# Nineteen of 33 down products as single fp32 matmuls on unsplit operands

## The edit

The 14 pairs whose low part GpSimd made (`SPLIT_PAIRS`) keep their three fp32r matmuls. The other 18 pairs and the shared expert now feed `prod` and an unsplit fp32 copy of the weights (`dn`) to one fp32 matmul; no `ph` and no `pl` is made for them. VectorE makes no high or low part of a product any more. `prod` gets seven buffers, `ph` and `pl` keep four, counted over the split pairs only. A buffer of `prod` is freed by the low part (split) or by the down product itself (whole). At the start, the down weights of the split pairs come in two pieces that are split; those of the others land in place in two pieces, one issued ahead of piece 3 and one ahead of piece 5. The slots of all steps are unchanged.

```diff
-DEPTH = 4
+DEPTH, PARTS = 7, 4
+SPLIT_PAIRS = [3, 4, 7, 9, 11, 19, 20, 23, 24, 25, 26, 27, 28, 29]
...
-        dn_hi, dn_lo = sb("dn_hi", [P, NP + 1, D], F32R), sb("dn_lo", [P, NP + 1, D], F32R)
+        NS = len(SPLIT_PAIRS)
+        WHOLE_PAIRS = [p for p in range(NP + 1) if p not in SPLIT_PAIRS]
+        dn_hi, dn_lo = sb("dn_hi", [P, NS, D], F32R), sb("dn_lo", [P, NS, D], F32R)
+        dn = sb("dn", [P, len(WHOLE_PAIRS), D])
...
+        def after_use(eng, b, p):
+
+            q = p - DEPTH if p >= DEPTH else max(q for q in range(NQ) if (q - p) % DEPTH == 0)
+            done, k = (low_ready, SPLIT_PAIRS.index(q)) if q in SPLIT_PAIRS else (down_done, q)
             if p >= DEPTH:
-                wait_low(eng, b, p - DEPTH)
+                done.wait(eng, b, k)
             else:
...
+                done.wait_previous(eng, b, k)
...
+        SPLITS = [up_quarter(0), up_quarter(1), up_quarter(2), down_half(0), up_quarter(3), down_half(1)]
+        UP_PIECE, DOWN_PIECE = [0, 1, 2, 4], [3, 5]
+        POOL_SPLITS = [5]
...
             for n, (src, hi, lo) in enumerate(SPLITS):
+                if n in (3, 5):
+                    land_whole(n // 4)
                 sp.dma_start(land[n], src).then_inc(s_piece[n], 16)
...
             def experts(b, mixer):
                 for p in range(NQ + 1):
-                    if p - 1 in POOL_LOWS:
-                        take_low(pool, b, p - 1)
+                    if p - 1 in SPLIT_PAIRS:
+                        low(b, p - 1)
...
-                    if p and p - 1 not in DVE_HIGHS:
+                    if p - 1 in SPLIT_PAIRS:
                         high(b, p - 1)
...
-                after_low(dve, b, p)
+                after_use(dve, b, p)
                 dve.tensor_tensor(prod[:, p % DEPTH, :], bank[U_BANK[p % len(U_BANK)]][:, :], cwb[:, i % BLOCKS, p % 2, :],
                                   ALU.mult)\
                     .then_inc(prod_ready.sem, 1)
-
-            def parts(b, p):
-
-                if p in DVE_HIGHS:
...
-                if p not in POOL_LOWS:
-                    take_low(dve, b, p)
...
                     if p:
                         weigh(b, p)
-                        parts(b, p - 1)
...
-                parts(b, NP - 1)
-                parts(b, NP)
...
+                if p in SPLIT_PAIRS:
+                    k = SPLIT_PAIRS.index(p)
+                    if b == 0 and k % (NS // 2) == 0:
+                        wait_split(pe, DOWN_PIECE[k // (NS // 2)])
+                    high_ready.wait(pe, b, k)
+                    low_ready.wait(pe, b, k)
+                    mm3(bank[Y_BANK][:, :], dn_hi[:, k, :], dn_lo[:, k, :], ph[:, k % PARTS, :], pl[:, k % PARTS, :],
+                        start=(p == 0), stop=(p == NP)).then_inc(down_done.sem, 1)
+                else:
+                    k = WHOLE_PAIRS.index(p)
...
+                    (prod_ready if p < NP else u_read).wait(pe, b, p)
+                    n = P if p < NP else F
+                    pe.matmul(bank[Y_BANK][:, :], dn[0:n, k, :], prod[0:n, p % DEPTH, :],
+                              start=(p == 0), stop=(p == NP)).then_inc(down_done.sem, 1)
```

More of the change, by code:

```diff
@@ L140, in build @@
         state, state_d = sb("state", [P, J - 1, DI]), sb("state_d", [N, J - 2, DI])
-        spare, prod = sb("spare", [P, 2, T]), sb("prod", [P, DEPTH, T])
-        ph, pl = sb("ph", [P, DEPTH, T], F32R), sb("pl", [P, DEPTH, T], F32R)
+        prod = sb("prod", [P, DEPTH, T])
+        ph, pl = sb("ph", [P, PARTS, T], F32R), sb("pl", [P, PARTS, T], F32R)
         gate_t = sb("gate_t", [P, T])
-        landing = sb("landing", [P, 4, NP // 4 * P])
+        landing = sb("landing", [P, 3, NP // 4 * P])
         x_res = sb("x_res", [P, J, D])
@@ L224, in build @@
         ws_up_landed, ws_down_landed, w_proj_landed = sem("ws_up_landed"), sem("ws_down_landed"), sem("w_proj_landed")
-        s_piece = [sem(f"expert_weights_{i}_landed") for i in range(8)]
+        s_piece = [sem(f"split_weights_{i}_landed") for i in range(6)]
+        s_whole = [sem(f"whole_down_weights_{i}_landed") for i in range(2)]
         s_const = sem("constants_made")
@@ L266, in build @@
         prod_ready = signal("weighted_hidden_ready", NP)
[L268 to L278, removed]
+        high_ready = signal("high_part_ready", NS)
+        low_ready = signal("low_part_ready", NS)
         down_done = signal("down_product_done", NQ)
@@ L301, in build @@
         CONSTANTS = 10
-        HIGHS_LATER, LOWS_LATER, LAST_UP_LOW = [2, 4, 6], [7, 11, 16], 8
+        HIGHS_LATER, LOWS_LATER, LAST_UP_LOW = [2], [7], 8
         def merge(*parts):
@@ L338, in after, with after_parts_use @@
                 signal_.wait_previous(eng, b)
[L340 to L345, removed]
+        def after_use(eng, b, p):
+            q = p - DEPTH if p >= DEPTH else max(q for q in range(NQ) if (q - p) % DEPTH == 0)
+            done, k = (low_ready, SPLIT_PAIRS.index(q)) if q in SPLIT_PAIRS else (down_done, q)
             if p >= DEPTH:
-                wait_low(eng, b, p - DEPTH)
+                done.wait(eng, b, k)
             else:
[L350 to L364, removed]
+                done.wait_previous(eng, b, k)
+        def after_parts_use(eng, b, k):
+            if k >= PARTS:
+                down_done.wait(eng, b, SPLIT_PAIRS[k - PARTS])
+            else:
+                down_done.wait_previous(eng, b, SPLIT_PAIRS[max(m for m in range(NS) if (m - k) % PARTS == 0)])
         def first(b):
@@ L378, in build @@
         QUARTER = NP // 4
-        land = [prod[:, 0:2, :].rearrange("p a t -> p (a t)"), spare[:, 0:2, :].rearrange("p a t -> p (a t)"),
-                xc[:, :, :].rearrange("p g t -> p (g t)"), decay[:, 0:2, :, :].rearrange("p j h t -> p (j h t)"),
-                landing[:, 0, :], landing[:, 1, :], landing[:, 2, :], landing[:, 3, :]]
+        land = [prod[:, 0:2, :].rearrange("p a t -> p (a t)"), landing[:, 0, :],
+                xc[:, :, :].rearrange("p g t -> p (g t)"),
+                decay[:, 0:2, :, :].rearrange("p j h t -> p (j h t)")[:, 0:NS // 2 * D],
+                landing[:, 1, :], landing[:, 2, 0:NS // 2 * D]]
@@ L384, in build, with up_quarter @@
         land_proj = mix[:, :, :, :].rearrange("p a h t -> p (a h t)")[:, 0:WP]
-        land_su, land_sd = gate_t[:, 0:F], gate_t[0:F, P:P + D]
-        def quarter(dram, hi, lo, q):
+        land_su = gate_t[:, 0:F]
+        def up_quarter(q):
             pairs = slice(q * QUARTER, (q + 1) * QUARTER)
-            return (dram[:, q * QUARTER * P:(q + 1) * QUARTER * P], hi[:, pairs, :].rearrange("p a t -> p (a t)"),
-                    lo[:, pairs, :].rearrange("p a t -> p (a t)"))
-        UP, DOWN = (w_up, up_hi, up_lo), (w_down, dn_hi, dn_lo)
@@ L394, in build, with down_half @@
[L394 to L397, removed]
+            return (w_up[:, q * QUARTER * P:(q + 1) * QUARTER * P], up_hi[:, pairs, :].rearrange("p a t -> p (a t)"),
+                    up_lo[:, pairs, :].rearrange("p a t -> p (a t)"))
+        def down_half(i):
+            pairs = slice(i * NS // 2, (i + 1) * NS // 2)
+            columns = slice((NP - NS + i * NS // 2) * D, (NP - NS + (i + 1) * NS // 2) * D)
+            return (w_down[:, columns], dn_hi[:, pairs, :].rearrange("p a t -> p (a t)"),
+                    dn_lo[:, pairs, :].rearrange("p a t -> p (a t)"))
@@ L399, in split_low @@
+        SPLITS = [up_quarter(0), up_quarter(1), up_quarter(2), down_half(0), up_quarter(3), down_half(1)]
+        UP_PIECE, DOWN_PIECE = [0, 1, 2, 4], [3, 5]
+        POOL_SPLITS = [5]
+        HALF_WHOLE = (NP - NS) // 2
         def split_low(eng, n):
             src, hi, lo = SPLITS[n]
-            eng.wait_ge(s_split_hi, 3 + n + 1)
+            eng.wait_ge(s_split_hi, 2 + n + 1)
             eng.tensor_tensor(lo, land[n], hi.bitcast(F32), ALU.subtract)\
@@ L409, in wait_split @@
             else:
-                eng.wait_ge(s_split_lo, 3 + n + 1)
+                eng.wait_ge(s_split_lo, 2 + n + 1)
         @block.sync
@@ L466, in _, with land_whole @@
             sp.dma_start(land_proj, w_proj).then_inc(w_proj_landed, 16)
+            def land_whole(i):
+                pairs = slice(i * HALF_WHOLE, (i + 1) * HALF_WHOLE)
+                sp.dma_start(dn[:, pairs, :].rearrange("p a t -> p (a t)"),
+                             w_down[:, i * HALF_WHOLE * D:(i + 1) * HALF_WHOLE * D]).then_inc(s_whole[i], 16)
             for n, (src, hi, lo) in enumerate(SPLITS):
+                if n in (3, 5):
+                    land_whole(n // 4)
                 sp.dma_start(land[n], src).then_inc(s_piece[n], 16)
@@ L478, in _ @@
             for s in (var_ready, rstd_ready, xw_ready, mix_ready, yg_ready, rs_ready, stated_ready,
-                      spread_ready, low_ready["pool"]):
+                      spread_ready, low_ready):
                 s.start(pool)
@@ L565, in add_residual, with low @@
                     .then_inc(fin_step.sem, 1)
+            def low(b, p):
+                k = SPLIT_PAIRS.index(p)
```

(52 more changed lines are left out.)

## The program it belongs to

```python
# x is the normed input; E = 64 experts, D = 128, F = 64; cw holds the 8 chosen weights of a token
shared = jax.nn.silu(xf @ Ws_up) @ Ws_down
h = jax.nn.silu(jnp.einsum('td,edf->etf', xf, W_up))
y = jnp.einsum('etf,efd->etd', h, W_down)
routed = jnp.einsum('etd,te->td', y, cw)
ffn = shared + routed
...
x = x + s * silu(ffn)
```

## The kernel as it stood

| | |
|---|---|
| time, median of 3 runs | 648.02 us (642.98 to 648.03) |
| the profiled execution | 650.87 us, span 649.1 us |
| TensorE matmuls (PE) | 564.5 us busy, 87% of the span |
| TensorE weight loads (PEld) | 441.9 us, 68% |
| VectorE (DVE) | 518.9 us, 80% |
| ScalarE (ACT) | 444.3 us, 68% |
| GpSimd (POOL) | 400.5 us, 62% |
| granted TensorE clock, mean | 0.957 |
| chain that ended last | PE 33%, DVE 23%, issue 16%, ACT 16%, POOL 5% |

### Profiler output for the unedited kernel

The page is one execution under the profiler, slowest core; times in us unless marked ns, Lnnn a source line. Parts: engine busy times, 40 slices in busy tenths (PEclk is TensorE's granted clock), DMA queues, the critical chain, the costliest instruction groups (busy, mean ns, idle before and its releaser), DMA issues.

```text
span 649.1 us, 9860 instructions
## 1 busy us (share of the span) xinstructions
PE 564.5 (87%) x2600; PEld 441.9 (68%) x2600; DVE 518.9 (80%) x1081; ACT 444.3 (68%) x871; POOL 400.5 (62%) x393
## 2 busy tenths in 40 slices
PE   2378889889998999889999899889998899988996
PEld 2256676667865777668767677658776688666884
DVE  4659968689688986889688996898878896878864
ACT  4568558585687758586686866688486856858654
POOL 2137846467467765668565765777556675647674
PEclk9977999779999999989999899999999799987999
DMA  7152221443216431433415432254314432144330
GB/s 288 66 193 99 111 102 42 162 132 136 107 43 209 151 142 66 162 106 131 147 33 192 157 123 105 67 172 160 115 65 171 128 133 98 38 166 130 134 126 16
DMA packets 35413, 79.90 MB, mean 123 GB/s; under 512 B 3296, under 2 KB 17824, under 8 KB 35360
## 3 DMA queue, kind: packets, MB, share of 16 engines
q1 hardware_dynamic: 34704, 79.05, 34.6%
q10 hardware_dynamic: 656, 0.24, 0.1%
HBM read 76.13 MB, written 3.15 MB: 122 GB/s over the span
## 4 chain that ended last, share of the span: by engine, by line
PE 33%; DVE 23%; issue 16%; ACT 16%; POOL 5%; DMA 3%; DVEq 1%; ACTq 1%; POOLq 0%; SPq 0%
PE bank L1044 9%; PE bank L1046 8%; PE bank L1045 8%; DVE prod L973 6%; DVE pl L363 4%; ACT bank L702 4%; ACT ph L717 3%; POOL pl L363 2%; DVE x_tok L789 2%; ACT L702 2%; PE bank L1147 2%; POOL spread_lo L513 2%; ACT L626 1%; PE bank L1131 1%; DMA cwb<-cw_rows 1%
## 5 line engine op out<-in xcount | busy, mean ns | idle before, releaser
L973 DVE TENSOR_TENSOR prod<-bank,cwb 128x512 f32<-128x512 f32 x256 | 172.5, 681 | 61.0 <-ACT bank L702 53.2
L717 ACT ACTIVATE ph<-prod 128x512 fp32r<-128x512 f32 (+1 forms) x256 | 159.8, 624 | 69.3 <-DVE prod L973 49.2
L363 POOL TENSOR_TENSOR pl<-prod,ph 128x512 fp32r<-128x512 f32 x112 | 153.4, 1377 | 78.1 <-ACT ph L717 50.9
L702 ACT ACTIVATE bank<-bank 128x512 f32<-128x512 f32 x256 | 150.1, 587 | 9.2 <-PE bank L1046 8.7
L363 DVE TENSOR_TENSOR pl<-prod,ph 128x512 fp32r<-128x512 f32 (+1 forms) x152 | 131.2, 867 | 4.3 <-ACT ph L717 2.6
L1044 PE MATMUL bank<-pl,dn_hi 128*128 128x512 f32 (+1 forms) x264 | 108.8, 412 | 24.6 <-POOL pl L363 14.5
L1044 PE MATMUL bank<-xl,up_hi 128*128 128x512 f32 (+1 forms) x264 | 117.3, 444 | 14.6 <-DVE prod L973 14.6
L1046 PE MATMUL bank<-xh,up_hi 128*128 128x512 f32 (+1 forms) x264 | 108.3, 410 | 0.0
L1045 PE MATMUL bank<-xh,up_lo 128*128 128x512 f32 (+1 forms) x264 | 107.8, 408 | 0.0
L1045 PE MATMUL bank<-ph,dn_lo 128*128 128x512 f32 (+1 forms) x264 | 105.7, 400 | 0.0
L1046 PE MATMUL bank<-ph,dn_hi 128*128 128x512 f32 (+1 forms) x264 | 105.4, 399 | 0.0
(11 more groups left out here) (144 smaller groups left out, 888.2 us busy)
## 6 DMA issues: line engine op xcount, KB each, us to landing
cwb<-cw_rows SPq DMA_DIRECT2D x128, 512.0 KB, 4.2
x_tok<-x SPq DMA_DIRECT2D x8, 256.0 KB, 2.7
x_res<-x SPq DMA_DIRECT2D x8, 256.0 KB, 2.7
out<-S SPq DMA_DIRECT2D x8, 256.0 KB, 4.5
landing<-w_down SPq DMA_DIRECT2D x3, 512.0 KB, 11.1
cw_rows<-cws SPq DMA_DIRECT2D x16, 64.0 KB, 2.1
prod<-w_up SPq DMA_DIRECT2D x1, 512.0 KB, 6.3
spare<-w_up SPq DMA_DIRECT2D x1, 512.0 KB, 7.2
```

The source lines that it names most:

```text
L363: eng.tensor_tensor(pl[0:n, p % DEPTH, :], prod[0:n, p % DEPTH, :], ph[0:n, p % DEPTH, :].bitcast(F32), ALU.subtract).then_inc(low_ready[l ...
L702: act.activation(hid[:, :], hid[:, :], ACT.Silu).then_inc(u_read.sem, 1)
L717: act.activation(ph[0:n, p % DEPTH, :], prod[0:n, p % DEPTH, :], ACT.Copy).then_inc(high_ready["act"].sem, 1)
L973: dve.tensor_tensor(prod[:, p % DEPTH, :], bank[U_BANK[p % len(U_BANK)]][:, :], cwb[:, i % BLOCKS, p % 2, :], ALU.mult)\
```

## Expected

TensorE was taken to bound the middle of each sequence, and waits for ScalarE, VectorE and GpSimd the turn between sequences. 648 - 32 given back + 23 added = 639 us, range 617 to 660 us.

## On the chip

New time over old: 0.9747, so faster.

| | before | after |
|---|---|---|
| time, median of 4 runs | 646.7 us (642.98 to 648.03) | 629.66 us (628.96 to 630.67) |
| ratio, 95% interval | 1 | 0.9747 (0.970 to 0.979) |
| profiled execution, span | 650.87 us, 649.1 us | 629.98 us, 628.3 us |
| PE matmuls, busy | 564.5 us | 566.1 us |
| VectorE, busy | 518.9 us, 80% | 393.0 us, 63% |

By the ratio the kernel is 2.5% faster, which is 16.4 us of 646.7 (the two medians lie 17.0 us apart). 639 us with a range of 617 to 660 us had been forecast.

The account below looks back on a forecast made before the run.

Parts of the forecast that it names:

- what the fp32 matmul takes: Down products: one fp32 matmul of 512 columns takes about 0.86 us, three fp32r matmuls 0.71 us, so 0.15 us more each.
- all of 23 us: TensorE's added matmul time: 2.9 us a sequence, 23 us in all; some 2 us fall in each full middle, paid at once.
- TensorE alone bounds the middle: Middle of each sequence: TensorE's timeline shows almost no gap from 290 to 329 us; VectorE and ScalarE hardly held it up.
- what is given back lies at the turn: Between two sequences TensorE waits for ScalarE, VectorE and GpSimd, some 7 us a sequence without matmul; time comes back there.
- 4 us a sequence, 32 us in all: Estimated time regained at the turns between sequences, as VectorE's low parts go and products, time steps and spreads come earlier.
- The strongest contrary case: Pairs 23 to 29 stay split, GpSimd sets the turn, only 1 us a sequence returns: 663 us; slower by over 1%: 0.31.

## Afterwards

### Why the direction was right and the size too small

**The main cause.** The kernel became 2.5% faster (646.7 to 629.66 us) because VectorE and ScalarE are loaded less: 152 subtractions and 144 copies are gone. With 152 idle subtractions put back on VectorE, for which no other engine waits, it took 645.26 us against 643.92 us before: the whole gain was gone. With 152 idle copies put back on ScalarE it took 638.33 us, by the ratios (0.9914 and 0.9747) two thirds of the gain gone. The two don't add up; either engine alone, loaded as before, makes TensorE wait again. So it is the load that counts: the shorter chain from product to down product was still there in both runs, and with VectorE loaded it gained nothing that shows. A part of VectorE's share reaches TensorE through GpSimd, and how large that part is wasn't separated.

**Right: what the fp32 matmul takes.** The forecast took 0.86 us for one of 512 columns, from a 256-column one in the trace before, against 0.71 us for three fp32r matmuls. Measured in a full stretch from start to start: 0.86 us, against 0.70 us.

**Wrong: that this would be paid in full.** The forecast added all of 23 us (152 times 0.15 us) to the time: some 2 us of a sequence's 2.9 us in the middle, where TensorE is full, and the rest elsewhere. With the fp32 matmuls alone, all high and low parts still made, the kernel took 647.26 us, by the ratio 0.36% more than before, or 2.3 us. With the parts gone they cost 10.3 us (618.45 us with three fp32r matmuls in their place, ratios 0.9587 and 0.9747); since the profiled execution of that run reached its first sequence 3.0 us earlier (39.3 us for 42.3), the matmuls' own share may be less. Two things took up the rest. First, a longer matmul fills a wait. In the middle of a sequence (from the transposes of x to those of the routing weights, 31.20 us long, with 8 of the 19 products) the longer matmuls added nothing while VectorE still made its parts (31.00 us), and 1.1 us once it didn't (29.30 to 30.40 us). The stretch ahead of the middle, with 4 products, then took 0.7 us more (14.80 to 15.50 us). So the 2 us were nearly paid there, but the other 7 products of a sequence added only 0.1 us (27.6 to 27.7 us, all at full clock). Second, the granted clock, to which the forecast gave no term: over all runs it averaged 0.985 with the fp32 matmuls alone and 0.970 before, 0.981 after the change and 0.969 with three fp32r matmuls again. A sequence that contains a stretch at the lower level is longer (77.50 us at a mean of 0.94 against 74.40 us at 1.00 in the trace before). At full clock the fp32 matmuls cost 0.8 to 0.9 us a sequence with the parts still made (75.2 and 75.3 us against 74.4 us), some 7 us in eight sequences, and 1.9 us with the parts gone (71.7 to 73.6 us, added up from stretches), some 15 us; that the clock gave back the 5 us between these and the measured 2.3 and 10.3 us fits these numbers but wasn't tried by itself.

**Wrong: that TensorE alone bounds the middle, and that what is given back lies at the turn.** The forecast held that VectorE and ScalarE hardly held TensorE up in the middle, and read this from a timeline of matmuls almost without gaps. But the records overlap, each (0.39 us) longer than the 0.23 us to the next start, so that short waits between them don't show as gaps. With the parts gone and TensorE's matmuls as before, this middle shrank from 31.20 to 29.30 us, while PE's busy time fell from 28.82 to 28.05 us with no matmul fewer: some 0.8 us of that "busy" time was waiting. The rest of a sequence at full clock gave back only 0.7 us (13.4 to 13.0 us ahead of the two full stretches and 11.0 to 10.7 us behind them). Right was that waits go there as well: of one sequence's recorded waits of TensorE 2.1 us went (6.0 to 3.9 us), among them the 1.3 us for VectorE's low parts.

**Mis-sized: what is given back.** The forecast had 4 us a sequence, 32 us in all. Measured with three fp32r matmuls in place of each fp32 one: 4.1% or 26.7 us for everything else together. In this the forecast had left out the start: with two of the three late pieces of down weights left unsplit, and nothing else, the kernel before took 639.52 us, by the ratio 5.4 us less. In the profiled executions the first sequence shows it (73.9 us for 79.9 us), where GpSimd had made the weights' low parts of 2.4 us each ahead of low parts that TensorE waits for. And the forecast gave no price to the buffers: with four product buffers in place of seven the kernel after took 635.95 us, by the ratios 1.2% more. These sizes overlap and aren't to be summed.

**The sum.** Forecast: 32 us back, 23 us paid, 9 us won. Measured: 26.7 us back, 10.3 us paid, 16.4 us won. Both terms were too large, the cost by far more; that the errors partly cancelled is luck. The strongest contrary case, 663 us, assumed that GpSimd sets the turn as before; but TensorE's wait for a low part of GpSimd at the turn halved (1.6 to 0.8 us), and over the whole kernel these waits fell from 14.5 to 7.8 us.

**What the profile alone overstates.** The spans of the two profiled executions lie 20.8 us apart, and the one of before had a mean clock of 0.957, as low as in any other run of it. At full clock a sequence gains 0.8 us; the first gains 10.4 us, of which 6.0 us went in the run with fewer weights to split, where a stretch at the lower clock also went; most of the rest lies in sequences where before the clock fell and after it didn't (77.5 to 74.5 us in the second, 78.1 to 73.8 us in the seventh).

### What to carry to other kernels

Price an added cost by what waits next to it: a longer instruction on the engine that looks full costs only what the neighbours don't already make it wait, and its busy time doesn't tell; look at the distance from start to start, and run the cost alone and the relief alone, which together show more than the change itself. To find out whether an engine's load or its place in the chain matters, put idle operations back that nobody waits for. And when work per item is dropped, look at the start as well: preparation of weights that goes with it could be up to a third of the gain here.

### What the runs showed of the hardware

Some of GpSimd's operations depend on what VectorE does. Its mean time for `spread_lo` (128x512, two inputs) is 1,164 ns after and 1,457 ns with the idle subtractions of two inputs put back on VectorE, while those lasted from 671 to 1,691 ns, median 682. With idle copies put back on ScalarE instead it stays at 1,164 ns. After:

```profile
L515 POOL TENSOR_TENSOR spread_lo<-upper,da_lo 128x512 fp32r<-128x512 f32 x32 | 37.2, 1164 | 0.0
```

With VectorE's load:

```profile
L517 POOL TENSOR_TENSOR spread_lo<-upper,da_lo 128x512 fp32r<-128x512 f32 x32 | 46.6, 1457 | 0.0
```

The Trainium skill, "SBUF — State Buffer", section "SBUF: two separate sides", says that a VectorE operation with two inputs in SBUF and a GpSimd operation that reads SBUF take turns on a shared port pair, each for a whole instruction; these numbers agree. GpSimd's low parts of products, though, take as long in both (1,360 and 1,364 ns). So a part of VectorE's load can reach TensorE through GpSimd; how large a part wasn't measured.

TensorE's clock was kept up by the change of matmuls itself: with only the fp32 matmuls put in, it averaged 0.985 over all runs in place of 0.970, and all six full sequences from 122.7 us on ran at 1.00 in the profiled execution, where before only one of six did. Before, matmuls behind the waits of the turn ran at the lower of the two levels, 1.2 GHz: after TensorE had waited 1.64 us for a low part of GpSimd and then some 0.5 us each for ScalarE and GpSimd, the granted clock from 360.5 to 364.2 us was 0.54, and an up product's matmul took 0.42 us from start to start in place of 0.24.

```profile
359.07 0.47 PE L1044 MATMUL bank<-pl,dn_hi 128*128 128x512 f32 x1 [1.64 <-POOL pl L363]
...
362.96 0.63 PE L1044 MATMUL bank<-xl,up_hi 128*128 128x512 f32 x1
363.38 0.63 PE L1045 MATMUL bank<-xh,up_lo 128*128 128x512 f32 x1
...
365.39 0.40 PE L1046 MATMUL bank<-xh,up_hi 128*128 128x512 f32 x1
365.63 0.39 PE L1044 MATMUL bank<-pl,dn_hi 128*128 128x512 f32 x1
```
